# A layer norm pair between scan and attention: batch-major chunks with a square root and a reciprocal, or sequence-major chunks with Ln and Exp

## What was changed

Norm A and norm B now go over sequence-major chunks: chunk c is the rows s = 2c and 2c + 1 of bufX, 256 tokens each, and TensorE turns them right out of bufX. In such a chunk scale and shift of the modulation are one value for each partition and row, and ScalarE applies them as scale and bias while it copies the turned chunk out of PSUM, in two instructions of 256 columns. Norm A is applied by VectorE, which subtracts the mean and multiplies by the reciprocal root in one instruction out of PSUM; norm B stays with ScalarE. The square root and VectorE's reciprocal become Ln and then Exp with scale -0.5, both on ScalarE. GpSimd copies h into bufA and ScalarE writes ln1 into bufH, both with a stride of 32 elements, into the batch-major places. The engines' programs are written out in full and not as loops.

```diff
...
-        xb, xn, hm, hb, xm = (two(n, [P, CH]) for n in ("mxb", "mxn", "mhm", "mhb", "mxm"))
-        stats = [two("mstatsA", [P, 4, 6]), two("mstatsB", [P, 4, 6])]
-        mv = [two("mmvA", [P, 4, 2]), two("mmvB", [P, 4, 2])]
-        std = [two("mstdA", [P, 4]), two("mstdB", [P, 4])]
-        rstd = [two("mrstdA", [P, 4]), two("mrstdB", [P, 4])]
-        pp = [[ps(st, f"mp{k}{i}", [P, CH]) for i in range(2)] for k in range(4)]
-        shift = [two("mshiftA", [P, 4]), two("mshiftB", [P, 4])]
+        xn, hb, xm = (two(n, [P, CH]) for n in ("mxn", "mhb", "mxm"))
+        statsA, statsB = two("mstatsA", [P, 4, 6]), two("mstatsB", [P, 4, 6])
+        mvA, mvB = two("mmvA", [P, 4, 2]), two("mmvB", [P, 4, 2])
+        rstdA, rstdB, shiftB = two("mrstdA", [P, 4]), two("mrstdB", [P, 4]), two("mshiftB", [P, 4])
+        ppA, ppB, ppC, ppD = ([ps(st, f"mp{k}{i}", [P, CH]) for i in range(2)] for k in "ABCD")
         blank = sb(st, "blank", [P, 5, 8, ROW])
-        spare = sb(st, "mspare", [P, 1])
-        (xb_ready, scaled, h_ready, h_kept, zeroed, blanked, cleared) = sems(
-            st, "m_xb_ready", "m_scaled", "m_h_ready", "m_h_kept", "m_zeroed", "m_blanked", "m_cleared")
-        turn_in, stats_made, mv_ready, std_ready, rstd_ready, normed, turn_out = (
-            sems(st, f"m_{n}_A", f"m_{n}_B")
-            for n in ("turn_in", "stats_made", "mv_ready", "std_ready", "rstd_ready", "normed", "turn_out"))
-        (l1_ready,) = sems(st, "m_l1_ready")
-        shift_ready = sems(st, "m_shift_ready_A", "m_shift_ready_B")
...
 
         @block.gpsimd
         def _(pool):
-            x1 = E.bufX[:].rearrange("p (s b) -> p b s", s=S)
-            for s in turns(pool, NCH, 3):
-                if c := s.back(0):
-                    wait(pool, turn_in[0], c.times(1, -1))
-                    nc.gpsimd.tensor_copy(xb[c.par][:].rearrange("p (b s) -> p b s", s=S),
-                                          x1[:, bass.ds(c.v * NB, NB), :]).then_inc(xb_ready, 1)
-                if s.static and s.v == 1:
-                    nc.gpsimd.memset(blank[:], 0.0).then_inc(zeroed, 1)
-                    pool.wait_ge(zeroed, 1)
-                    nc.gpsimd.tensor_copy(blank[:, :, :, D], E.const("empty").rearrange("p (n r) -> p n r", r=8)).then_inc(
-                        blanked, 1)
-                if c := s.back(3):
-                    pool.wait_ge(scaled, c.times(1, 1))
-                    wait(pool, turn_in[1], c.times(1, -1))
-                    wait(pool, h_kept, c.times(1, -1))
-                    nc.gpsimd.tensor_tensor(hb[c.par][:].rearrange("p (b s) -> p b s", s=S),
-                                            hm[c.par][:].rearrange("p (b s) -> p b s", s=S),
-                                            E.mod[:, 3, :].unsqueeze(1).to_broadcast([P, NB, S]), ALU.add).then_inc(h_ready, 1)
+            ha = E.bufA[:].rearrange("p (b s) -> p s b", s=S)
+            nc.gpsimd.memset(blank[:], 0.0).then_inc(zeroed, 1)
+            pool.wait_ge(zeroed, 1)
+            nc.gpsimd.tensor_copy(blank[:, :, :, D], E.const("empty").rearrange("p (n r) -> p n r", r=8)).then_inc(blanked, 1)
+            for c in range(NCH):
+                pool.wait_ge(hb_ready, c + 1)
+                nc.gpsimd.tensor_copy(ha[:, 2 * c:2 * c + 2, :],
+                                      hb[c % 2][:].rearrange("p (s b) -> p s b", b=B)).then_inc(h_kept, 1)
 
         @block.tensor
         def _(pe):
-            def turn(c, src, dst):
+            def turn(src, dst, done):
                 for j in range(4):
-                    i = nc.tensor.transpose(dst[c.par][:, j * P:(j + 1) * P], src[c.par][:, j * P:(j + 1) * P], E.ident)
-                return i
-
-            for s in turns(pe, NCH, 6):
-                if c := s.back(3):
-                    pe.wait_ge(normed[0], c.times(1, 1))
-                    wait(pe, scaled, c.times(1, -1))
-                    turn(c, xn, pp[1]).then_inc(turn_out[0], 1)
-                if c := s.back(1):
-                    pe.wait_ge(xb_ready, c.times(1, 1))
-                    wait(pe, normed[0], c.times(1, -1))
-                    turn(c, xb, pp[0]).then_inc(turn_in[0], 1)
-                if c := s.back(6):
-                    pe.wait_ge(normed[1], c.times(1, 1))
-                    wait(pe, l1_ready, c.times(1, -1))
-                    turn(c, xm, pp[3]).then_inc(turn_out[1], 1)
-                if c := s.back(4):
-                    pe.wait_ge(h_ready, c.times(1, 1))
-                    wait(pe, normed[1], c.times(1, -1))
-                    turn(c, hb, pp[2]).then_inc(turn_in[1], 1)
+                    i = nc.tensor.transpose(dst[:, j * P:(j + 1) * P], src[:, j * P:(j + 1) * P], E.ident)
+                i.then_inc(done, 1)
+
+            def turn_x(c):
+                wait(pe, normed_A, c - 1)
+                turn(E.bufX[:, c * CH:(c + 1) * CH], ppA[c % 2], turned_A)
+
+            turn_x(0)
+            for n in range(NCH + 4):
+                if 0 <= (c := n - 4) < NCH:
+                    pe.wait_ge(normed_B, c + 1)
+                    wait(pe, l1_ready, c - 1)
+                    turn(xm[c % 2], ppD[c % 2], back_B)
+                if 0 <= (c := n - 2) < NCH:
+                    pe.wait_ge(hb_ready, c + 1)
+                    wait(pe, normed_B, c - 1)
+                    turn(hb[c % 2], ppC[c % 2], turned_B)
+                if 0 <= (c := n - 1) < NCH:
+                    pe.wait_ge(normed_A, c + 1)
+                    wait(pe, hb_ready, c - 1)
+                    turn(xn[c % 2], ppB[c % 2], back_A)
+                if n + 1 < NCH:
+                    turn_x(n + 1)
 
         @block.vector
         def _(dve):
-            def statistics(k, c):
-                dve.wait_ge(turn_in[k], c.times(1, 1))
+            def statistics(c, turned, pp, stats, stats_made, mv, mv_ready):
+                dve.wait_ge(turned, c + 1)
                 for j in range(4):
-                    i = nc.vector.bn_stats(stats[k][c.par][:, j, :], pp[2 * k][c.par][:, j * P:(j + 1) * P])
-                i.then_inc(stats_made[k], 1)
-
-                dve.wait_ge(stats_made[k], c.times(1, 1))
-                nc.vector.tensor_copy(spare[:], E.eps)
+                    i = nc.vector.bn_stats(stats[c % 2][:, j, :], pp[c % 2][:, j * P:(j + 1) * P])
+                i.then_inc(stats_made, 1)
+                dve.wait_ge(stats_made, c + 1)
                 for j in range(4):
-                    i = nc.vector.bn_aggr(mv[k][c.par][:, j, :], stats[k][c.par][:, j, :])
-                i.then_inc(mv_ready[k], 1)
-
-            def scale_and_shift(k, c):
-
-                dve.wait_ge(std_ready[k], c.times(1, 1))
-                wait(dve, normed[k], c.times(1, -1))
-                nc.vector.reciprocal(rstd[k][c.par][:], std[k][c.par][:]).then_inc(rstd_ready[k], 1)
-                dve.wait_ge(rstd_ready[k], c.times(1, 1))
-                nc.vector.scalar_tensor_tensor(shift[k][c.par][:], mv[k][c.par][:, :, 0], -1.0, rstd[k][c.par][:],
-                                               ALU.mult, ALU.mult).then_inc(shift_ready[k], 1)
-
-            for s in turns(dve, NCH, 5):
-                if c := s.back(2):
-                    scale_and_shift(0, c)
-                if c := s.back(1):
-                    statistics(0, c)
-                if c := s.back(5):
-                    scale_and_shift(1, c)
-                if c := s.back(3):
-                    dve.wait_ge(turn_out[0], c.times(1, 1))
-                    wait(dve, h_ready, c.times(1, -1))
-                    nc.vector.tensor_tensor(hm[c.par][:].rearrange("p (b s) -> p b s", s=S),
-                                            pp[1][c.par][:].rearrange("p (b s) -> p b s", s=S),
-                                            E.mod[:, 4, :].unsqueeze(1).to_broadcast([P, NB, S]), ALU.mult).then_inc(scaled, 1)
-                if c := s.back(4):
-                    statistics(1, c)
-                    dve.wait_ge(h_ready, c.times(1, 1))
-                    nc.vector.tensor_copy(E.bufA[:, bass.ds(c.v * CH, CH)], hb[c.par][:]).then_inc(h_kept, 1)
+                    i = nc.vector.bn_aggr(mv[c % 2][:, j, :], stats[c % 2][:, j, :])
+                i.then_inc(mv_ready, 1)
+
+            for n in range(NCH + 3):
+                if n < NCH:
+                    statistics(n, turned_A, ppA, statsA, stats_A, mvA, mv_A)
+                if 0 <= (c := n - 3) < NCH:
+                    dve.wait_ge(rstd_B, c + 1)
+                    nc.vector.scalar_tensor_tensor(shiftB[c % 2][:], mvB[c % 2][:, :, 0], -1.0, rstdB[c % 2][:],
+                                                   ALU.mult, ALU.mult).then_inc(shift_B, 1)
+                if 0 <= (c := n - 1) < NCH:
+                    dve.wait_ge(rstd_A, c + 1)
+                    wait(dve, back_A, c - 1)
+                    for j in range(4):
+                        i = nc.vector.tensor_scalar(xn[c % 2][:, j * P:(j + 1) * P], ppA[c % 2][:, j * P:(j + 1) * P],
```

(89 more changed lines are left out.)

## The computation

```
x = x + ga * scan_block(h)                            # x: 32 x 256 x 128
h = _layernorm(x) * (1 + cb) + sb                     # norm A, modulated by row s
# ffn block, on h:
ln1 = (h - mean(h)) * rsqrt(var(h) + EPS) * w + b     # norm B
qkv = ln1 @ qkv_weight.T
...                                                   # attention; h itself is the residual
```

## The kernel as it stood

| what | value |
|---|---|
| time, median of 3 | 1689.98 us (1689.93 to 1690.85) |
| the profiled execution: its time, its span | 1694.61 us, 1692.5 us |
| first and last instruction of norm_mid, from the span's start | 755.5 us, 847.8 us |
| VectorE, ScalarE, TensorE matmul, GpSimd busy in 800 to 810 us | 9.60, 7.88, 6.52, 4.93 us |
| granted TensorE clock in the same stretch | 0.67 of full speed |
| last scalar and matrix work of the scan before it | 751.2 to 752.8 us |
| first Exp of attention, with a table load of 1.28 us ahead of it | 875.2 us |

### Its profile

How to read it: one execution, slowest core, us unless ns; L and a number is a source line. 1 busy time by engine, 2 the same in 40 slices (tenths; PEclk the granted TensorE clock), 3 DMA queues, 4 the chain that set the end, 5 groups by cost and what they waited for, 6 DMA issues and landing times. The chain is left out here.

```text
span 1692.5 us, 17312 instructions
## 1 busy us (share of the span) xinstructions
PE 1236.3 (73%) x5376; PEld 710.6 (42%) x5376; DVE 1164.5 (69%) x1989; ACT 961.6 (57%) x1526; POOL 748.4 (44%) x540
## 2 busy tenths in 40 slices
PE   2449898989899998975657776655510799999963
PEld 2214343333333333324534454344410577767652
DVE  6439989898999999968859888857620234333423
ACT  4679697969796978526857777742310233233210
POOL 3623140413222222014334444406777388787881
PEclk9959999999999999996668989855555899999985
DMA  5000000000000000009200000001111455555437
GB/s 231 0 0 0 1 1 0 1 0 0 0 1 0 0 1 0 0 0 352 66 0 1 0 0 0 1 1 44 54 54 53 96 84 78 82 86 83 57 34 206
DMA packets 80283, 70.67 MB, mean 42 GB/s; under 512 B 7744, under 2 KB 70624, under 8 KB 79712
## 3 DMA queue, kind: packets, MB, share of 16 engines
q1 hardware_dynamic: 50784, 46.61, 9.0%
q0 software_dynamic: 27136, 19.15, 8.5%
q10 hardware_dynamic: 2304, 4.20, 0.7%
HBM read 28.97 MB, written 40.96 MB: 41 GB/s over the span
## 5 line engine op out<-in xcount | busy, mean ns | idle before, releaser
L646 DVE TENSOR_TENSOR_SCAN g<-a,w 128x1024 f32<-128x1024 f32 x256 | 563.4, 2266 | 20.6 <-PE yp L456 16.8
L456 PE MATMUL yp<-g,diag_cb 128*128 128x512 f32 x1024 | 480.2, 613 | 72.3 <-DVE yg L631 37.1
L538 ACT ACTIVATE a<-dt,A 128x1024 f32<-128x1024 f32 x256 | 286.8, 1143 | 103.9 <-DVE g L646 103.4
L456 PEld LDWEIGHTS yp<-g,diag_cb 128*128 128x128 f32 x1024 | 190.8, 193 | 355.8 <-issue 202.1
L1424 POOL DMA_INDIRECT sums<-eyo,etoken x160 | 250.2, 1564 | 46.9 <-issue 42.3
L1371 ACT ACTIVATE ehid<-e_pH 128x512 f32<-128x512 f32 x160 | 95.5, 597 | 216.2 <-PE e_pH L1353 216.2
L1387 DVE TENSOR_SCALAR eyo<-e_pY,eweight 128x128 f32<-128x128 f32 x160 | 45.0, 344 | 188.5 <-DMA sums<-eyo,etoken 134.8
L591 POOL TENSOR_TENSOR u<-u,tap 128x1024 f32<-128x1024 f32 x48 | 113.2, 2359 | 137.3 <-ACT tap L500 133.9
L1236 POOL DMA_INDIRECT slots<-orows,oidx x128 | 123.1, 962 | 90.7 <-DVE oidx L1197 52.0
L1360 PEld LDWEIGHTS e_pY<-w,ehid 128*128 128x128 f32 x1280 | 149.1, 192 | 18.7 <-issue 18.7
L1353 PE MATMUL e_pH<-exT,w 128*128 128x512 f32 x320 | 148.7, 608 | 7.9 <-DVE exT L1379 7.8
(11 more groups left out here) (199 smaller groups left out, 2012.9 us busy)
## 6 DMA issues: line engine op xcount, KB each, us to landing
slots<-blank SPq DMA_DIRECT2D x20, 528.0 KB, 5.5
exr<-slots SPq DMA_DIRECT2D x40, 264.0 KB, 3.0
sums<-blank SPq DMA_DIRECT2D x13, 512.0 KB, 6.4
w<-in_w SPq DMA_DIRECT2D x16, 256.0 KB, 3.7
bufH<-sums SPq DMA_DIRECT2D x8, 512.0 KB, 7.5
out<-cfo ACTq DMA_DIRECT2D x16, 256.0 KB, 3.8
bufH<-in_x SPq DMA_DIRECT2D x1, 3072.0 KB, 13.8
bufX<-in_xT SPq DMA_DIRECT2D x1, 3072.0 KB, 21.9
```

The costliest lines, as they stand in the source:

```text
L456: i = nc.tensor.matmul(yp[:, q * CH:(q + 1) * CH], E.diag_cb[:, h, n, :], g_[j % G_RING][:, q * CH:(q + 1) * CH], start=(n == 0), stop=(n ...
L538: nc.scalar.activation(a[j_ring(g, j)][:], dt[g % 2][:, h, :], ACT.Exp, scale=E.A[:, h, n:n + 1]).then_inc(decay_ready, 1)
L646: nc.vector.tensor_tensor_scan(g_[j % G_RING][:], a[j_ring(g, j)][:], w[:, h, :], 0.0, ALU.mult, ALU.add).then_inc(scanned, 1)
```

## Expected

The prediction took ScalarE, with its table loads, to bound the changed block: 78 us more, less about 9 for fill and drain and 1.3 at attention, makes +67 us, so 1757 us, range 1744 to 1770.

## On the chip

The kernel now needs 3.9% more time.

The changed kernel takes 1755.67 us, median of 4 executions (1753.11 to 1758.23), against 1689.95 us before (median of 4): ratio 1.0391, 95% interval 1.0371 to 1.0412. It is 66 us slower. The span of the profiled execution is 1751.3 us (its time 1753.11 us), against 1692.5 us. These two spans differ by less than the medians because the profiled execution of the kernel before took 1694.61 us, 4.7 above its median, and that of the changed kernel is the shortest of its four.

A forecast was written before the change was run, and what follows sets the result against it.

The forecast's parts named there:

- VectorE bounds the block before, at about 4.9 us a chunk: Norm block before: VectorE busy 9.60 of 10 us; sixteen chunks are 78 us, 92.6 us with filling and draining.
- Every Ln and every Exp will be preceded by a table load: Changed norm block, ScalarE: 32 roots alternating Ln and Exp bring 64 table loads, 82 us.
- the sum: Whole kernel: the block's growth, less fill and drain and attention's saved load, reaches the end as +67 us, 1757 us.
- A load costs 1.28 us and nothing more: ScalarE in the changed block: each table load takes 1.28 us, behind the waits in its queue, and hides nothing.
- ScalarE sets the cadence after the change, at 9.75 us a chunk: Changed block: norm writes, modulated pieces and two roots fill ScalarE for 9.75 us a chunk; VectorE's near 4 us fits inside.
- the handovers: ScalarE's chunk in the changed block: small handovers between its pieces, included in the 9.75 us.
- the term for the cadence: Changed block, sixteen chunks at ScalarE's pace in place of VectorE's: 16 x (9.75 - 4.9) = 78 us more.
- Fill and drain give back about 9 us: Ends of the changed block: shorter, as iterations there carry only one root or none; about 9 us back.
- Attention finds Exp loaded, 1.3 us: Start of attention, after the block: Exp's table is already loaded, saving 1.3 us.
- Without the loads the block would turn in 4.7 to 5.3 us and gain some 3 us at its ends: Changed block by its savings on VectorE and GpSimd alone: cadence 4.7 to 5.3 us, some 3 us gained at the ends.
- the case without the loads: Strongest way to the other side: one table serves Ln and Exp, kernel ends near 1685 us; faster was given 6%.

The follow-up runs named there:

- 6.83 with two: The changed kernel with Identity in place of Exp for norm A alone, leaving two table loads a chunk: 1720.37 us, a single execution.

## Afterwards

### Why the prediction was right

It said that the change makes the kernel slower, from 1690 to 1757 us; the changed kernel takes 1755.67. The main cause of the 66 us is the 64 table loads of 1.283 us that ScalarE carries out ahead of Ln and Exp in the norm block, 82.2 us of its time there, where the kernel before has one load. In the full turns nothing of them is hidden. With Sqrt and Identity in place of Ln and Exp, and so the same instructions without 63 of the loads, the kernel takes 1679.8 us, and the stretch of the block is 76.1 us shorter. With the root put back to Sqrt on ScalarE and a reciprocal on VectorE, and all else of the change kept, the kernel takes 1683.7 us (ratio to before 0.9953); with Ln and Exp alone put into the kernel before, it takes 1762.3 us (ratio 1.0436).

Point by point:

- **VectorE bounds the block before, at about 4.9 us a chunk.** Right: the ln1 writes of the kernel before are 4.97 us apart in the mean, and VectorE is busy for 9.60 of 10 us. The block takes 92.3 us; 92.6 was said.
- **Every Ln and every Exp will be preceded by a table load.** Right, and it is the step that carried the sum. It was read off the scan of the same kernel, where an Exp between a Ln and a Silu got a load of its own, with no use of a table that serves both. The profile after has 32 loads at the Ln and 32 at the Exp. The Trainium skill, page "ScalarE: Activation LUTs", section "Table sets: the hidden batching unit", counts Ln followed by Exp as one load, from a set that holds both; the traces here show two, and the measurement decides. Had Ln and Exp shared one load here, the block would, as an estimate, have run like the one with Sqrt and Identity, the same instructions with one load, and that kernel takes 1679.8 us.
- **A load costs 1.28 us and nothing more.** Nearly: 1.35 us a load in a full turn, from 9.54 us with four loads, 6.83 with two and 4.13 with none to pay for. The same page of the Trainium skill, section "What ACT_TABLE_LOAD costs", gives 1283 ns for the load, which the trace has to the nanosecond, and about 1380 ns of drain with it; here load and drain together came to 1.35 us, not the 2.66 of the page.
- **ScalarE sets the cadence after the change, at 9.75 us a chunk.** It does, at 9.54 us, and the terms were off in both directions. The ln1 write was put at 0.8 us, by the contiguous one of before; with its new stride of 32 elements it lasts 1.19 us and holds the engine for 1.00. A root was put at 3.16 us and takes 3.02, as the Exp lasts 0.2 us and the next instruction starts 0.11 us after it. The two modulated pieces take 1.02 us where 0.8 to 0.95 was said. And the handovers, put at about a quarter of a microsecond, cost next to nothing. So the term for the cadence was put at 16 x (9.75 - 4.9) = 78 us and is 16 x (9.54 - 4.97) = 73.1.
- **Fill and drain give back about 9 us.** Right: beyond 16 full turns the block had 92.3 - 16 x 4.97 = 12.8 us before, and 156.8 - 16 x 9.54 = 4.2 us after, 8.6 less. The block was thus forecast to grow by 78 - 9 = 69 us and grew by 64.5. The kernel's median grew by 65.7 where 67 was said, closer than the block; that is in part luck, as the forecast was 4.5 us too large in the block, and about 1 us between block and medians is within the spread of the executions.
- **Attention finds Exp loaded, 1.3 us.** The load of 1.28 us ahead of its first Exp is gone. From attention's first scalar instruction to that Exp it is 23.3 to 24.6 us in the three kernels whose last root ends with an Exp and 25.6 to 27.1 in the three others. From the same first instruction up to the statistics of the routing norm the six lie between 257.9 and 261.3 us, in no clear order, so no more than the load itself is shown.
- **Without the loads the block would turn in 4.7 to 5.3 us and gain some 3 us at its ends.** This step missed, without harm to the sum, as ScalarE's longer turn hid it. With Sqrt and reciprocal in the changed block the turn is 4.51 us in the mean, and with two activations and one table 4.30. The prediction gave no working for its 4.7 to 5.3, so which part of it was mis-sized stays open. The runs show turns of that length only where the granted clock of TensorE is 0.50 and VectorE waits 0.85 us for its transposes: 5.11 us with Sqrt and reciprocal, 4.69 to 4.85 with one table. Where nearly full clock is granted that wait is gone. With Sqrt and reciprocal a turn granted 0.93 takes 4.05 us, 3.91 of them VectorE's work. The ends gave nearly nothing: 84.5 - 16 x 4.51 = 12.3 us beyond the full turns, against 12.8 before. The kernel ended at 1683.7 us with Sqrt and reciprocal and at 1679.8 with the same instructions and one table, where 1685 was named for the case without the loads; on the chip of these runs the kernel before takes 1691.8 and not 1690.

### What to carry to other kernels

Before replacing a function of ScalarE, look in the trace of the same kernel for the two functions in neighbourhood, and count the loads between them; multiply by the number of alternations and ask whether ScalarE has that time to spare. Ln and Exp in place of Sqrt and reciprocal took two reciprocals of 0.15 to 0.17 us a chunk off VectorE and brought ScalarE four loads of 1.28 us: a small instruction moved off the limiting engine can cost another far more in loading. A lower busy share is no gain by itself: in the kernel before with only Ln and Exp put in, VectorE fell from 9.60 to 4.44 of 10 us, and the kernel was 4.4% slower. When a change has several parts, judge them apart: here all of it but the root was worth 0.5%, and the root that came with it cost 4.4%.

### What the runs showed of the hardware

- TensorE's clock changed within the block, and with it the kernel's limit. In the changed kernel with Sqrt and Identity in place of Ln and Exp four transposes took 1.06 us in the turns at 0.50 of full speed (1.2 GHz) and 0.60 us in those at 1.00 (2.4 GHz), and the chunk 4.69 to 4.85 or 4.12 to 4.15 us: in the first VectorE waits for TensorE, in the second ScalarE is full. In the changed kernel, where TensorE waits up to 4 us a turn, the rows show 0.50 almost throughout, with ScalarE busy for 9.88 of 10 us all the same.
- A tiny two-input VectorE instruction can stand behind GpSimd. In the kernel before, the shift of norm A (128 x 4 elements) took 683 ns in the mean and that of norm B, the same instruction, 163 ns. The long ones overlap GpSimd's copy of the next chunk and end with it: one ran from 799.38 to 800.20 us, the copy from 798.91 to 800.17. With Ln and Exp alone put into that kernel the same instruction starts later and is shorter: in three chunks it took 1.00, 0.33 and 0.25 us, each time ending 0.02 us after the copy, and 0.16 us once it started after the copy's end (805.53 against 805.17 us). In the kernel before this is about 0.66 us a chunk of the engine that bounds it, and the changed kernel has no shift of norm A. That it is the copy that holds it is argued from these coincidences, and no run isolated it.
- Writing ScalarE's result with a stride of 32 elements took 1194 ns for 128 x 512, against 796 to 811 ns contiguous, from PSUM in both. What the reading side or the two-row shape adds to it wasn't taken apart.
